# Second expert layer of a transformer block: index copies two blocks ahead, paddings at fixed places below each expert's rows

## The chip, the cores and the metric

The kernel runs on one core of a Trainium2 chip. The metric is the device time of one execution in microseconds (us). One core has TensorE (PE, matmuls and transposes), VectorE (DVE), ScalarE (ACT), GpSimd (POOL) and SyncE (SP, which here only issues transfers), each with its own instruction stream. They are ordered by semaphores alone.

## The reference, cut to what matters

4096 tokens (4 sequences of 1024) of width 512 pass through a first sparse expert layer, a gated linear attention layer, a feed-forward layer (width 1408), and a second expert layer. The last part is what the change touches:

```
x   = x + attention_and_feed_forward(layernorm(x))
xn  = layernorm(x)                               # 4096 x 512
lg  = clip(xn @ gate_w.T, -50, 50)               # 8 experts
top_w, top_idx = top_k(lg, 2);  rw = softmax(top_w)
out = x + 0.5 * sum_k rw[k] * (xn @ M[top_idx[k]])   # M[e]: W.T plus the expert's sparse part
```

So every token has a first expert (k = 0) and a second one (k = 1), and each pair (k, expert) owns a list of tokens, 16 lists in all.

## The kernel before, in words

`feed_forward` does the feed-forward layer, and the second expert layer behind it. Tokens come in 8 spans of 512. In span s, PE does 11 steps f of gate, up and down matmuls, and the routing of span s - 1 is laid between these steps. SP is written out span by span: it loads `rows`, waits for `added`, stores the span before to `out` (L1635) and loads the transposed input of the next span with `load_h` (L1608).

The routing of a span (`take_stats`, `norm`, `choose`, `place` on DVE) gives each token its row in `slots`, a DRAM buffer in which pair `ke` of the 16 owns REGION = 4224 rows from row `ke * REGION` on. `counts[:, :, 0]` holds the next free row of each list. POOL then scatters the normed rows, each 514 or 515 words with the token's number and its weight beside the 512 values, by indirect transfers (L1703), four for k = 0 and four for k = 1 per span. They count up `gone`, and in the last span `gone_last[0]` and `gone_last[1]`.

After the last span, DVE builds two tables of 78 blocks of 128 rows (39 for each k, HALF = 39): `te`, the expert of each block, and `tb`, the block's first row in `slots`. Blocks are numbered along the lists. The rows behind the last row of a list have to be filled with a padding whose token number is 4096, which the indirect transfers skip. Before the change, `pad` (L1601) writes 128 such rows (from the spare rows at `SPARE`) behind each list, 8 of them issued by SP and 8 by ACT, once DVE has written `pad_i` (L1951).

Then the block loop runs over n = 0 to 77 with RING = 6 buffers. The step for block n, by engine:

- SP, `load(n)` (L1669): reads the row from the table, waits until the scatter of block n - 6 has landed (`sent_out`), and loads 128 rows of `slots` into `xt`. Block 0 waits beforehand for both tables (`tab_s`), for `gone_last[0]` and for `pads[0]`; block 39 for `gone_last[1]` and `pads[1]`.
- PE, `expert(n)`: four transposes of block n + 1 (L2103, `turn_x`), then 12 matmuls of block n into `ps_y` (L796).
- ACT, `take_x` (L1805): copies the transposed block to `xE[..][0]` (high half).
- DVE, `add(n)`: `take_index(n + 3)` (L1982, waits for `xt` of block n + 3 and for the scatter of block n - 3), `take_x_low(n + 1)` (L1976, the low half, which the matmuls of block n + 1 wait for), then the weighted sum `cur = ps_y * gate + cur` (L1994).
- POOL, `step(n)`: the gather of block n + 2 from `out` into `cur` (L1711, waits for the index), then the scatter of block n to `out` (L1717, waits for the sum).

At n = 38 POOL waits until every scatter has landed before it gathers blocks 39 and 40, since k = 1 reads rows that k = 0 wrote.

Of the kernel before, what the change touches and what calls it, by code (L numbers as in the profile page):

```python
# [17 lines left out]
I32 = mybir.dt.int32  # L18
ALU = mybir.AluOpType
# [3 lines left out]
P = 128  # L23
# [3 lines left out]
TOK = B * T  # L27
NT = TOK // P
E = 8
# [6 lines left out]
REGION = TOK + P  # L36
# [11 lines left out]
class Phase:  # L48
# [17 lines left out]
    def sb(self, name, shape, dt=F32):  # L66
        return self.ctx.enter_context(self.nc.sbuf_tensor(f"{self.name}_{name}", shape, dt))
# [4 lines left out]
    def sem(self, name):  # L72
        self.sems.append(self.nc.alloc_semaphore(f"{self.name}_{name}"))
        return self.sems[-1]
# [21 lines left out]
def bc(ap, axis, n):  # L96

    a = ap.unsqueeze(axis)
    shape = list(a.shape)
    shape[axis] = n  # L100
    return a.broadcast_to(shape)
# [1375 lines left out]
def feed_forward(nc, cst, arena, h2T, norm_w, w_gate, w_up, w_down, base, out, gate_w, slots, m_store):  # L1477
# [10 lines left out]
    SPARE = 2 * E * REGION  # L1488
    HALF = (TOK + E * (P - 1)) // P
    RING = 6  # L1490
    LEAD, AHEAD = 2, 3
    assert 2 * HALF % RING == 0 and HALF % RING == RING // 2
    with Phase(nc, "ff", recycle=True) as ph:
        sb, sem = ph.sb, ph.sem
# [39 lines left out]
        far, w0 = sb("far", [P, TS]), sb("w0", [P, TS])  # L1534
        token = sb("token", [P, NT], I32)
        region = sb("region", [P, 2 * E])
        count_i, pad_i = sb("count_i", [P, 2 * E], I32), sb("pad_i", [P, 2 * E], I32)
        blocks, blocks_to, one_e = (sb(n, [P, 2 * E]) for n in ("blocks", "blocks_to", "one_e"))
        blk, te, tb, past = (sb(n, [P, 2, HALF]) for n in ("blk", "te", "tb", "past"))
        tile_tab = sb("tile_tab", [1, 2, 2 * HALF], I32)  # L1540
# [19 lines left out]
            sem(n) for n in ("turned", "copied", "multiplied", "taken", "scored", "clipped", "chose", "counted", "placed", "vec"))  # L1560
        end, far_s, m_in, spare_s, blank, tab_s, pad_rows = (
            sem(n) for n in ("end", "far", "m_in", "spare", "blank", "tab", "pad_rows"))
        gone_last = [sem(f"gone_last{k}") for k in range(2)]
# [25 lines left out]
        def spans(eng, body):  # L1589
# [3 lines left out]
            with eng.Fori(0, NSP // 2 - 1) as pair:  # L1593
                for s in range(2):
                    body(pair * 2 + (s + 2), s)

        def pad(eng, k, part):

            for ke in range(k * E + part, (k + 1) * E, 2):
                row = eng.snap(eng.value_load(pad_i[0:1, ke:ke + 1], min_val=0, max_val=(2 * E - 1) * REGION + TOK))  # L1600
                eng.dma_start(slots[bass.ds(row, P), :], slots[SPARE:SPARE + P, :]).then_inc(pads[k], 16)  # L1601

        with nc.Block() as block:
            @block.sync
            def _(sp):
                def load_h(s, u):
                    wait(sp, up_s, (s - 1) * NF)
                    sp.dma_start(hh[u][:].bitcast(F32), h2T[:, :, :, s * SPAN:(s + 1) * SPAN]).then_inc(h_in[u], 16)  # L1608
# [3 lines left out]
                for f in range(NF):  # L1612
# [3 lines left out]
                    st = bt[f % 2]  # L1616
# [11 lines left out]
                for s in range(NSP):  # L1628
                    u = s % 2
                    wait(sp, x_out[u], (s - u) * 8)  # L1630
                    wait(sp, gone[u], (s // 2) * 2 * TS * 16)
                    sp.dma_start(rows[u], base_v[s]).then_inc(b_in[u], 16)
                    if s > 0:
                        sp.wait_ge(added, s)
                        sp.dma_start(out_v[s - 1], rows[1 - u]).then_inc(x_out[1 - u], 16)  # L1635
                        if s < NSP - 1:
                            load_h(s + 1, 1 - u)
                done = (NSP - 1) * NF
                last_chunk = [((e + 1) * 2 * KC * D - 1) // CHUNK_F for e in range(E)]
# [9 lines left out]
                for e in range(E):  # L1649
                    if last_chunk[e] >= NF - 1:  # L1650
                        fetch(e)
                sp.wait_ge(pad_rows, 1)
                sp.wait_ge(spare_s, 16)
                for k in range(2):
                    pad(sp, k, 0)
                sp.wait_ge(gone[0], NSP // 2 * 2 * TS * 16)
# [20 lines left out]
            def _(pool):  # L1677
# [3 lines left out]
                          allow_small_or_imprecise_dtypes=True).then_inc(made, 1)  # L1681
                pool.iota(region[:], pattern=[[REGION, 2 * E]], base=0, channel_multiplier=0,
                          allow_small_or_imprecise_dtypes=True).then_inc(made, 1)
                pool.iota(blk[:], pattern=[[0, 2], [1, HALF]], base=0, channel_multiplier=0,
                          allow_small_or_imprecise_dtypes=True).then_inc(made, 1)
                pool.iota(token[:], pattern=[[P, NT]], base=0, channel_multiplier=1).then_inc(made, 1)
                pool.memset(past[:, 0, :], float(-SPARE)).then_inc(made, 1)
                pool.memset(past[:, 1, :], float(E * REGION - SPARE)).then_inc(made, 1)
                pool.wait_ge(made, 8)
                for kc in range(KC):  # L1690
# [48 lines left out]
            def _(act):  # L1739
# [54 lines left out]
                for f in range(3, 10):  # L1794
                    route(NSP - 1, f)
                act.wait_ge(pad_rows, 1)
                act.wait_ge(spare_s, 16)
                for k in range(2):
                    pad(act, k, 1)
                act.wait_ge(up_s, NSP * NF)  # L1800
# [12 lines left out]
            def _(dve):  # L1813
# [31 lines left out]
                st.chain(dve.memset(keep[:, :, 0:1], 0.0))  # L1845
                dve.wait_ge(made, 12)
                st.chain(dve.tensor_copy(counts[:, :, 0], region[:]))
# [102 lines left out]
                last = counts[:, :, 0]  # L1950
                dve.tensor_copy(pad_i[:], last).then_inc(pad_rows, 1)  # L1951
                st.chain(dve.tensor_tensor(blocks[:], last, region[:], ALU.subtract))
                st.chain(dve.tensor_scalar(count_i[:], blocks[:], float(P - 1), None, ALU.add))
                st.chain(dve.tensor_scalar(count_i[:], count_i[:], 7, None, ALU.logical_shift_right))
                st.chain(dve.tensor_copy(blocks[:], count_i[:]))
                for k in range(2):
                    half = slice(k * E, (k + 1) * E)
                    st.chain(dve.tensor_tensor_scan(blocks_to[:, half], one_e[:, half], blocks[:, half], 0.0, ALU.mult, ALU.add))
                for k in range(2):
                    some = slice(k * E, (k + 1) * E - 1)  # L1960
                    st.chain(dve.tensor_tensor(over[:, k], bc(blk[:, k], 1, E - 1), bc(blocks_to[:, some], 2, HALF), ALU.is_ge))
                    st.chain(dve.tensor_reduce(te[:, k], over[:, k].rearrange("p e j -> p j e"), AX.X, ALU.add))
                    st.chain(dve.tensor_tensor(over[:, k], over[:, k], bc(blocks[:, some], 2, HALF), ALU.mult))
                    st.chain(dve.tensor_reduce(tb[:, k], over[:, k].rearrange("p e j -> p j e"), AX.X, ALU.add))
                dve.tensor_copy(tile_tab[:, 0, :], te[0:1].rearrange("p k j -> p (k j)")).then_inc(tab_s, 1)
                st.chain(dve.tensor_tensor(tb[:], blk[:], tb[:], ALU.subtract))
                st.chain(dve.scalar_tensor_tensor(out=tb[:], in0=tb[:], scalar=float(P), in1=past[:], op0=ALU.mult, op1=ALU.add))
                st.chain(dve.scalar_tensor_tensor(out=tb[:], in0=te[:], scalar=float(REGION), in1=tb[:], op0=ALU.mult, op1=ALU.add))
                for k in range(2):
# [4 lines left out]
                def take_x_low(n, r):  # L1974
                    dve.wait_ge(x_high, n + 1)
                    dve.tensor_tensor(xE[r % 2][1], ps_X[r % 2], xE[r % 2][0].bitcast(F32), ALU.subtract).then_inc(x_low, 1)  # L1976

                def take_index(n, r, q):
                    dve.wait_ge(xt_in[r], q * 16 + 16)
                    wait(dve, sent_out[r], q * 16)  # L1980
                    dve.sem_inc(ordered, 1)
                    dve.tensor_copy(idx[r][:], xt[r][:, D + 1:D + 2].bitcast(I32)).then_inc(idx_in, 1)  # L1982

                def add(n, r, q, k):
                    m = n + AHEAD
                    if not isinstance(n, int) or m < 2 * HALF:
                        take_index(m, (r + AHEAD) % RING, q + (r + AHEAD) // RING)
                    m = n + 1
                    if not isinstance(n, int) or m < 2 * HALF:
                        take_x_low(m, (r + 1) % RING)  # L1990
                    dve.wait_ge(y_made, n + 1)
                    dve.wait_ge(cur_in[r], q * 16 + 16)
                    gate = xt[r][:, D + 2:D + 3] if k == 0 else xt[r][:, 0:1]
                    dve.scalar_tensor_tensor(out=cur[r], in0=ps_y[r], scalar=gate.bitcast(F32), in1=cur[r],  # L1994
                                             op0=ALU.mult, op1=ALU.add).then_inc(summed, 1)
                for n in range(AHEAD):
                    take_index(n, n, 0)
# [4 lines left out]
            def _(pe):  # L2002
# [60 lines left out]
                def body(s, u):  # L2063
                    first = isinstance(s, int) and s == 0
                    wait(pe, h_in[u], (s - u) * 8 + 16)
                    for f in range(NF):
# [19 lines left out]
                        elif not first:  # L2086
                            down(g - 1, NF - 1, False, True)
                pe.wait_ge(made, 12)
                spans(pe, body)
# [101 lines left out]
```

## Time and profile before

| what | us |
|---|---|
| median of 3 runs (2314.81 to 2315.26) | 2314.82 |
| the profiled execution | 2316.05 |
| its span, first to last instruction | 2314.4 |
| PE busy over the span | 1995.9 (86%) |
| DVE busy | 1065.5 (46%) |
| ACT busy | 647.9 (28%) |
| POOL busy | 621.1 (27%) |
| DMA traffic over the span | 293.50 MB |

The profiled execution is one run with the profiler on. Its own time lies 1.65 us above its span, which holds what is around the first and the last instruction, and 1.23 us above the median of the runs. "L1703" is line 1703 of the kernel before. "SPq", "ACTq" and "POOLq" are the queues on which an engine issues transfers.

### The profile page before, as it was taken

What the parts mean: (1) busy time and instruction counts of PE and PEld (TensorE: products, weight loads), DVE (VectorE), ACT (ScalarE), POOL (GpSimd) and SP (SyncE); (2) the same over time, 40 slices, a digit from 0 to 9 for tenths busy, and PEclk for the clock granted to TensorE, in tenths of its full rate; (3) what the DMA queues carried; (4) which work ended last, traced back from release to release, by engine and by line L of the source; (5) the groups of instructions that cost most, each with busy time, mean ns of one, the idle gap of its engine ahead of it and who ended that gap; (6) DMA issues with size and microseconds to landing.
All of it is one profiled execution on the core that took longest, in us unless ns stands there. A gap on an engine that the chain in (4) does not pass through costs nothing. (4 is left out here: it accounts for less than half of the span.)

```text
span 2314.4 us, 35176 instructions
## 1 busy us (share of the span) xinstructions
PE 1995.9 (86%) x10969; PEld 1594.0 (69%) x10970; DVE 1065.5 (46%) x2340; ACT 647.9 (28%) x1204; POOL 621.1 (27%) x689
## 2 busy tenths in 40 slices
PE   6514299985999999999959999999999999389997
PEld 4302188864888888888738877877777877367776
DVE  5528722215777777777635322313232231434443
ACT  1204333334444444444324221211211111111111
POOL 0673211112333333333210000101011010246554
PEclk9757599997999999999969999999999999689999
DMA  5365577754222222222134202203031125667674
GB/s 204 93 200 195 180 245 244 245 182 132 74 83 82 82 86 85 84 85 85 42 118 136 92 15 96 87 23 110 1 110 56 55 74 207 221 212 210 179 215 147
DMA packets 168912, 293.50 MB, mean 127 GB/s; under 512 B 26065, under 2 KB 71314, under 8 KB 167852
## 3 DMA queue, kind: packets, MB, share of 16 engines
q1 hardware_dynamic: 130996, 189.28, 26.0%
q0 software_dynamic: 37568, 100.90, 13.2%
q10 hardware_dynamic: 256, 2.11, 0.3%
q8 instruction: 56, 0.92, 0.2%
q14 instruction: 36, 0.29, 0.0%
HBM read 165.27 MB, written 138.49 MB: 131 GB/s over the span
## 5 line engine op out<-in xcount | busy, mean ns | idle before, releaser
L796 PE MATMUL ff_ps_g<-ff_hh,arena 128*128 128x512 f32 x1056 | 270.5, 405 | 16.5 <-DMA ff_hh<-h2T 11.4
L796 PE MATMUL ff_acc<-arena,ff_aT 128*128 128x512 f32 x1056 | 260.9, 396 | 0.0
L796 PE MATMUL ff_ps_u<-ff_hh,arena 128*128 128x512 f32 x1056 | 260.7, 395 | 0.0
L1928 DVE TENSOR_TENSOR ff_act<-ff_ps_u,ff_sg 128x512 f32<-128x512 f32 x88 | 60.9, 692 | 419.4 <-PE ff_ps_u L796 350.0
L796 PEld LDWEIGHTS ff_ps_g<-ff_hh,arena 128*128 128x128 f32 x1056 | 197.5, 191 | 65.2 <-issue 20.6
L796 PEld LDWEIGHTS ff_ps_u<-ff_hh,arena 128*128 128x128 f32 x1056 | 198.6, 188 | 48.7
L796 PEld LDWEIGHTS ff_acc<-arena,ff_aT 128*128 128x128 f32 x1056 | 198.5, 188 | 48.3
L796 PE MATMUL e_ps_y<-M,e_xT 128*128 x864 | 218.0, 402 | 2.1 <-issue 1.1
L1703 POOL DMA_INDIRECT slots<-ff_bt,ff_sent x64 | 62.1, 970 | 535.6 <-DVE ff_sent L1917 518.5
L796 PEld LDWEIGHTS e_ps_y<-M,e_xT 128*128 128x128 f32 x864 | 159.1, 190 | 34.8 <-issue 4.0
L796 PE MATMUL ff_acc<-arena,ff_hh 128*128 x624 | 159.6, 405 | 6.0 <-DVE ff_hh L1976 5.6
L796 PEld LDWEIGHTS ff_acc<-arena,ff_hh 128*128 128x128 f32 x624 | 114.8, 190 | 31.8 <-issue 8.0
L887 DVE TENSOR_TENSOR e_xT<-e_ps_T,e_xT 128x512 fp32r<-128x512 f32 x72 | 49.8, 692 | 186.2 <-ACT e_xT L894 186.2
L1789 ACT CAST ff_aT<-ff_act 128x512 fp32r<-128x512 f32 x88 | 54.7, 621 | 277.2 <-DVE ff_act L1928 241.5
L1786 ACT ACTIVATE ff_sg<-ff_ps_g 128x512 f32<-128x512 f32 x88 | 52.6, 598 | 254.1 <-PE ff_ps_g L796 254.0
L796 PE MATMUL at_ps_four<-at_w,at_ogT 128*128 128x512 f32 x384 | 98.6, 407 | 3.5 <-DVE at_ogT L1319 3.5
L796 PE MATMUL at_ps_qk<-at_w,at_hT 128*128 128x512 f32 x384 | 98.0, 404 | 1.5 <-DVE at_state L1309 1.3
L796 PE MATMUL at_ps_zg<-at_w,at_hT 128*128 128x512 f32 x384 | 99.2, 407 | 0.0
L796 PE MATMUL at_ps_four<-at_w,at_hT 128*128 128x512 f32 x384 | 97.7, 402 | 0.0
L1931 DVE TENSOR_TENSOR ff_aT<-ff_act,ff_aT 128x512 fp32r<-128x512 f32 x88 | 61.0, 693 | 75.0 <-ACT ff_aT L1789 75.0
L1132 POOL DMA_INDIRECT at_yk<-routed,at_idx x64 | 80.6, 1259 | 36.2 <-POOL at_idx L1128 26.4
L796 PEld LDWEIGHTS at_ps_four<-at_w,at_ogT 128*128 128x128 f32 x384 | 74.7, 195 | 22.3 <-DVE at_ogT L1319 4.2
(361 smaller groups left out, 3273.1 us busy)
## 6 DMA issues: line engine op xcount, KB each, us to landing
ff_hh<-slots SPq DMA_DIRECT2D x78, 257.0 KB, 3.2
e_xt<-dispatched SPq DMA_DIRECT2D x72, 256.0 KB, 2.7
routed<-e_yt SPq DMA_DIRECT2D x72, 256.0 KB, 2.1
m_store<-M POOLq DMA_DIRECT2D x64, 256.0 KB, 2.8
h2T<-at_h2T SPq DMA_DIRECT2D x32, 512.0 KB, 3.5
ff_hh<-h2T SPq DMA_DIRECT2D x8, 2048.0 KB, 10.2
arena<-m_store SPq DMA_DIRECT2D x8, 2048.0 KB, 8.4
table<-sp_zero SPq DMA_DIRECT2D x4, 2048.0 KB, 19.0
```

The source lines that it names most:

```text
L796: m = pe.matmul(out, lhs[a], rhs[b], start=first and n == 0, stop=last and n == 2)
L887: dve.tensor_tensor(xT[u][1][:], ps_T[u][:], xT[u][0][:].bitcast(F32), ALU.subtract).then_inc(low, 1)
L1132: pool.indirect_dma_start(yk[k][u][:], None, routed, bass.IndirectOffsetOnAxis(ap=idx[u][:, k:k + 1], axis=0)).then_inc(y_in[u], 16)
L1703: pool.indirect_dma_start(slots, bass.IndirectOffsetOnAxis(ap=sent[u][:, k, t:t + 1], axis=0), src[:, t, 1 - k:1 - k + ROW], None).then_in ...
L1786: act.activation(sg[:], ps_g[:], ACT.Silu).then_inc(silu_s, 1)
L1789: act.copy(aT[b][0][:], act_f[:]).then_inc(high, 1)
L1928: dve.tensor_tensor(act_f[:], ps_u[:], sg[:], ALU.mult).then_inc(act_s, 1)
L1931: dve.tensor_tensor(aT[b][1][:], act_f[:], aT[b][0][:].bitcast(F32), ALU.subtract).then_inc(low, 1)
```

## The change

Two edits, both in `feed_forward`.

First, the order in DVE's step: the low half of block n + 1 is taken first, and behind it the index of block n + 2 (no longer n + 3, ahead of the low half). Ahead of the loop two indices are taken in place of three.

Second, the paddings. Each list starts 128 rows higher (`region` has base P), and the 128 rows below it, at `ke * REGION`, are filled from the spare rows by SP in spans 1 and 2, eight transfers each, behind `load_h`. Function `pad`, `pad_i` and `past` are gone, and so are the waits of SP and ACT for `pad_rows`. Blocks are cut from the last row of a list downwards, so that the last block of a list reaches down into the padding. The table needs a jump between lists for this (`leap`), made with two more operations; three operations on 78 elements become one on 78 and two on 39.

```
-    LEAD, AHEAD = 2, 3
+    LEAD = 2
@@ SP, spans
+                    if s in (1, 2):
+                        for ke in range((s - 1) * E, s * E):
+                            sp.dma_start(slots[ke * REGION:ke * REGION + P, :], slots[SPARE:SPARE + P, :]).then_inc(pads[s - 1], 16)
@@ SP, after the last span
-                sp.wait_ge(pad_rows, 1)
-                sp.wait_ge(spare_s, 16)
-                for k in range(2):
-                    pad(sp, k, 0)
@@ POOL
-                pool.iota(region[:], pattern=[[REGION, 2 * E]], base=0, channel_multiplier=0,
+                pool.iota(region[:], pattern=[[REGION, 2 * E]], base=P, channel_multiplier=0,
-                pool.memset(past[:, 0, :], float(-SPARE)).then_inc(made, 1)
-                pool.memset(past[:, 1, :], float(E * REGION - SPARE)).then_inc(made, 1)
@@ ACT
-                act.wait_ge(pad_rows, 1)
-                act.wait_ge(spare_s, 16)
-                for k in range(2):
-                    pad(act, k, 1)
@@ DVE, tables
-                dve.tensor_copy(pad_i[:], last).then_inc(pad_rows, 1)
+                st.chain(dve.tensor_tensor(leap[:, 0:2 * E - 1], last[:, 1:], last[:, 0:2 * E - 1], ALU.subtract))
+                st.chain(dve.scalar_tensor_tensor(out=leap[:, 0:2 * E - 1], in0=blocks[:, 0:2 * E - 1], scalar=float(P),
+                                                  in1=leap[:, 0:2 * E - 1], op0=ALU.mult, op1=ALU.add))
...
-                    st.chain(dve.tensor_tensor(over[:, k], over[:, k], bc(blocks[:, some], 2, HALF), ALU.mult))
+                    st.chain(dve.tensor_tensor(over[:, k], over[:, k], bc(leap[:, some], 2, HALF), ALU.mult))
...
-                st.chain(dve.tensor_tensor(tb[:], blk[:], tb[:], ALU.subtract))
-                st.chain(dve.scalar_tensor_tensor(out=tb[:], in0=tb[:], scalar=float(P), in1=past[:], op0=ALU.mult, op1=ALU.add))
-                st.chain(dve.scalar_tensor_tensor(out=tb[:], in0=te[:], scalar=float(REGION), in1=tb[:], op0=ALU.mult, op1=ALU.add))
+                st.chain(dve.scalar_tensor_tensor(out=tb[:], in0=blk[:], scalar=float(-P), in1=tb[:], op0=ALU.mult, op1=ALU.add))
+                for k in range(2):
+                    st.chain(dve.tensor_scalar(tb[:, k], tb[:, k], last[:, k * E:k * E + 1], float(-P - SPARE), ALU.add, ALU.add))
@@ DVE, add(n, r, q, k)
-                    m = n + AHEAD
-                    if not isinstance(n, int) or m < 2 * HALF:
-                        take_index(m, (r + AHEAD) % RING, q + (r + AHEAD) // RING)
                     m = n + 1
                     if not isinstance(n, int) or m < 2 * HALF:
                         take_x_low(m, (r + 1) % RING)
+                    m = n + LEAD
+                    if not isinstance(n, int) or m < 2 * HALF:
+                        take_index(m, (r + LEAD) % RING, q + (r + LEAD) // RING)
...
-                for n in range(AHEAD):
+                for n in range(LEAD):
                     take_index(n, n, 0)
```

## Rows read from the trace of the kernel before

**Rows 1.** Page, head: the span.
```profile
span 2314.4 us, 35176 instructions
```
**Rows 2.** Stages: start:end, length, busy us of PE, PEld, DVE, ACT, POOL, PEclk, DMA share, GB/s.
```profile
1355.00:1445.00 90.00, 90.00 (x408) 71.66 (x407) 26.52 (x66) 18.07 (x29) 8.85 (x9) 1.00 0.20 71
...
2000.00:2003.00 3.00, 0.62 (x3) 0.52 (x3) 2.00 (x11) 0.84 (x1) 0.00 (x0) 0.50 0.00 0
...
2018.00:2021.00 3.00, 0.00 (x0) 0.00 (x0) 0.00 (x0) 0.00 (x0) 0.00 (x0) 0.50 1.07 308
...
2050.00:2100.00 50.00, 47.90 (x235) 38.52 (x236) 22.29 (x45) 8.21 (x14) 29.54 (x29) 1.00 0.71 205
```
**Rows 3.** Timeline, gap before the block loop: start, length, engine, line, operation.
```profile
2007.25 0.17 DVE L1951 CAST ff_pad_i<-ff_counts 128x16 int32<-128x16 f32 x1
...
2008.40 11.65 SPq L1601 DMA_DIRECT2D slots<-slots  x8
...
2011.51 0.96 POOL L1703 DMA_INDIRECT slots<-ff_bt,ff_sent  x1 [0.30 <-issue]
...
2014.93 0.19 DVE L1972 TENSOR_SCALAR ff_tile_tab<-ff_tb 1x78 int32<-1x78 f32 x1
...
2025.39 33.05 SPq L1669 DMA_DIRECT2D ff_hh<-slots  x11
...
2031.91 0.15 DVE L1982 COPY ff_idx<-ff_hh 128x1 int32<-128x1 int32 x1 [16.79 <-DMA ff_hh<-slots]
...
2034.19 4.37 PE L796 MATMUL ff_acc<-arena,ff_hh 128*128 x12 [1.05 <-DVE ff_hh L1976]
```
**Rows 4.** PE's timeline in the block loop; in brackets idle time before, and its releaser.
```profile
2038.69 1.64 PE L796 MATMUL ff_acc<-arena,ff_hh 128*128 x6
...
2171.39 3.03 PE L796 MATMUL ff_ps_T<-arena,ff_hh 128*128 x12
...
2177.72 5.48 PE L796 MATMUL ff_ps_r<-arena,ff_hh 128*128 x12 [3.01 <-DVE ff_hh L1976]
...
2183.47 3.22 PE L796 MATMUL ff_acc<-arena,ff_hh 128*128 x12
...
2295.79 3.02 PE L796 MATMUL ff_acc<-arena,ff_hh 128*128 x12
...
2298.95 3.03 PE L796 MATMUL ff_ps_T<-arena,ff_hh 128*128 x12
2301.82 2.96 PE L796 MATMUL ff_ps_r<-arena,ff_hh 128*128 x12
```
**Rows 5.** Waits 2034 to 2306 us: us in total, times, longest.
```profile
DVE ff_idx L1982 <- DMA ff_hh<-slots: 98.7, 66, 3.4
```
**Rows 6.** Timeline, block 2: sum on DVE, then its scatter on POOL.
```profile
2041.86 3.02 PE L796 MATMUL ff_acc<-arena,ff_hh 128*128 x12
...
2044.92 0.75 DVE L1994 SCALAR_TENSOR_TENSOR ff_bt<-ff_acc,ff_hh,ff_bt 128x512 f32<-128x512 f32 x1 [1.55 <-PE ff_acc L796]
...
2046.59 1.01 POOL L1717 DMA_INDIRECT out_dram<-ff_bt,ff_idx  x1 [0.80 <-issue]
```
**Rows 7.** Landing times: gathers and scatters of `out`, then the loads L1669.
```profile
DMA to landing us min/median/max: 2.1/3.7/4.8
...
DMA to landing us min/median/max: 2.6/3.2/6.4
```
**Rows 8.** Chain of waits: a slow round of blocks 60 and 66 (start, us, what).
```profile
2249.26 4.34 DMA out_dram<-ff_bt,ff_idx
...
2253.76 4.18 DMA ff_hh<-slots
```
**Rows 9.** Landing times of the routing's scatters L1703, 1480 to 1580 us.
```profile
DMA to landing us min/median/max: 2.7/3.0/3.8
```
**Rows 10.** POOL's timeline, a stretch in which it is behind.
```profile
2122.95 1.02 POOL L1717 DMA_INDIRECT out_dram<-ff_bt,ff_idx  x1 [0.30 <-DVE ff_idx L1982]
2124.27 1.02 POOL L1711 DMA_INDIRECT ff_bt<-out_dram,ff_idx  x1 [0.31 <-issue]
```

More of the change, by code:

```diff
@@ L1536, in feed_forward @@
         region = sb("region", [P, 2 * E])
-        count_i, pad_i = sb("count_i", [P, 2 * E], I32), sb("pad_i", [P, 2 * E], I32)
+        count_i = sb("count_i", [P, 2 * E], I32)
         blocks, blocks_to, one_e = (sb(n, [P, 2 * E]) for n in ("blocks", "blocks_to", "one_e"))
-        blk, te, tb, past = (sb(n, [P, 2, HALF]) for n in ("blk", "te", "tb", "past"))
+        blk, te, tb = (sb(n, [P, 2, HALF]) for n in ("blk", "te", "tb"))
+        leap = sb("leap", [P, 2 * E])
         tile_tab = sb("tile_tab", [1, 2, 2 * HALF], I32)
@@ L1560, in feed_forward @@
             sem(n) for n in ("turned", "copied", "multiplied", "taken", "scored", "clipped", "chose", "counted", "placed", "vec"))
-        end, far_s, m_in, spare_s, blank, tab_s, pad_rows = (
-            sem(n) for n in ("end", "far", "m_in", "spare", "blank", "tab", "pad_rows"))
+        end, far_s, m_in, spare_s, blank, tab_s = (
+            sem(n) for n in ("end", "far", "m_in", "spare", "blank", "tab"))
         gone_last = [sem(f"gone_last{k}") for k in range(2)]
@@ L1595, in spans @@
                     body(pair * 2 + (s + 2), s)
[L1597 to L1601, printed above, removed]
         with nc.Block() as block:
@@ L1686, in _ @@
                 pool.iota(token[:], pattern=[[P, NT]], base=0, channel_multiplier=1).then_inc(made, 1)
-                pool.memset(past[:, 0, :], float(-SPARE)).then_inc(made, 1)
-                pool.memset(past[:, 1, :], float(E * REGION - SPARE)).then_inc(made, 1)
-                pool.wait_ge(made, 8)
+                pool.wait_ge(made, 6)
                 for kc in range(KC):
@@ L1845, in _ @@
                 st.chain(dve.memset(keep[:, :, 0:1], 0.0))
-                dve.wait_ge(made, 12)
+                dve.wait_ge(made, 10)
                 st.chain(dve.tensor_copy(counts[:, :, 0], region[:]))
@@ L2087, in body @@
                             down(g - 1, NF - 1, False, True)
-                pe.wait_ge(made, 12)
+                pe.wait_ge(made, 10)
                 spans(pe, body)
```

## The prediction

> **What bounds the kernel now.** I read the head of the page first (span 2314.4 us [rows 1]) and then the table by stage. In the feed-forward spans PE is busy for 90.00 of 90 us at granted clock 1.00, while the DMA share is 0.20 [rows 2]: nothing there can be won by this change. Two places at the end are different.
>
> The first is the gap before the block loop. From 2018 to 2021 us no compute engine does anything, yet the DMA share is 1.07 [rows 2]. The timeline says why [rows 3]: the paddings are issued from 2008.40, SP's first load of a block only at 2025.39, its rows are there at 2031.91, and PE's first expert matmul starts at 2034.19. The block table was ready at 2014.93 + 0.19 = 2015.12, ten microseconds before that first load; between them lies only the wait for scatters and paddings. The expert matrices are not what is late: the DMA engines stood still from 2000 to 2003 us [rows 2].
>
> The second is the block loop itself, 78 blocks. PE is its busiest engine, but with 47.90 of 50 us and not 50 [rows 2]. Its timeline gives the pace when nothing holds it up: starts at 2295.79 and 2298.95, so 3.155 us per block (12 matmuls and 4 transposes, rounded between these rows) [rows 4]. From the first start, 2034.19 [rows 3], to the last, 2301.82 [rows 4], it takes 267.63 us. Split up:
> - first interval 2034.19 to 2038.69, mostly at the granted clock 0.50 (1.2 of 2.4 GHz) that stood over the gap before [rows 2]: 4.50;
> - last interval without transposes, 2298.95 to 2301.82: 2.87;
> - 75 intervals at 3.155: 236.6;
> - the change from k = 0 to k = 1: 2171.39 to 2183.47 is 12.08 for two intervals, so 12.08 - 6.31 = 5.8, and about 0.2 in the next one: 6.0 [rows 4];
> - what is left: 267.63 - 4.50 - 2.87 - 236.6 - 6.0 = 17.7 us. These are recurring stalls.
>
> Whose they are: DVE waits 98.7 us in 66 waits, for rows of `slots`, in front of the index copy [rows 5]. Most of this costs nothing, but in the order of before the low half of block n + 1 stands behind the index of block n + 3, and PE waits for the low half.
>
> **Why the order matters: the budget of a round.** Let s(n) be the start of block n's matmuls. For block 2, s = 2041.86, the sum begins at 2044.92 and takes 0.75, the scatter starts at 2046.59 = s + 4.73 [rows 6]. From a scatter's start to the landing of the load that reuses its buffer takes 3.7 + 3.2 + about 0.2 of SP = 7.1 us by the medians [rows 7]; a slow round took 2249.26 to 2253.76 + 4.18 = 8.7 [rows 8].
> Before: the index of block n + 3 needs the scatter of block n - 3. To keep PE at its pace, the low half (0.7, estimated like the 0.75 of the sum) must start by s(n) + 2.3 or so, that is the rows must be in by s(n) + 2.1 = s(n - 3) + 11.6. The scatter starts at s(n - 3) + 4.73, which leaves 6.9 us for a round that takes 7.1 to 8.7. So it stalls in about every round, by 0 to 2 us. That is the 17.7 us.
> After: the index of block n + 2 needs the scatter of block n - 4, and stands behind the low half. It must be ready by the time DVE wants to do the sum, s(n) + 3.0, and for POOL (gather before scatter, see below) by about s(n) + 2.2. The budget is 12.62 + 2.2 - 4.73 = 10.1 us, against 7.1 and 8.7. The path over PE is no shorter: the transposes of block n + 6 stand in front of the matmuls of block n + 5, at s(n) + 15.5, so 10.8 us from the scatter. No round seen would reach either.
>
> **The change, part by part.**
>
> *Start of the loop.* SP will wait for three things. (a) The four scatters of k = 0: the last starts at 2011.51 [rows 3]; such a scatter lands after a median of 3.0, 2.7 to 3.8 [rows 9], so 2014.5. (b) The paddings of k = 0: written 700 us earlier, no wait. (c) The tables: 2015.12 before. Two chained operations on 15 columns are added, the cast of `pad_i` goes, and three operations on 78 elements become one and two on 39. Small operations here take 0.17 and 0.19 [rows 3]; I take +0.2 in all, between -0.1 and +0.7: 2015.3. From a table in SBUF to a transfer that uses it took from 2007.25 + 0.17 to 2008.40, 0.98 [rows 3]. So the first load is issued at 2016.3. It lands after 3.2 (median; 2.6 to 6.4 [rows 7], the 6.4 being the first load of before, with paddings still under way): 2019.5 instead of 2031.91. That is **-12.4 us**, with ends -13.1 and -9. Loads 1 and 2 follow it and DVE now needs two indices and not three before the first low half; I take nothing for it.
> The Trainium skill, page "DMA: Bandwidth & Descriptors", section "Queues, rings and completion order", says that an SDMA engine takes turns between the queues with work, a packet at a time. The k = 1 scatters (until 2018 or so) would then share the engines with the first load, whose 257 KB would take about twice their pure transfer time; from 308 GB/s [rows 2] that is an estimate of 0.8 us more, so -11.6 in place of -12.4. No row separates this.
>
> *The loop's order.* The recurring stalls go: **-17.7**. What is late next? Nothing but PE. POOL: a gather and a scatter take 1.32 to 1.33 each, start to start, when POOL is behind [rows 10], 2.65 per block, under 3.155. The gather of block n + 2 now waits for an index made only at about s(n) + 1.65; the scatter of n - 1 occupies POOL until s(n) + 2.6 anyway (4.73 - 3.155 + 1.01), so the gather moves little, and it has until the sum of block n + 2, s(n) + 9.3, to land, which it does at 2.9 + 3.7 = s(n) + 6.6. Behind the index copy on DVE stands only the sum of block n, and behind this on POOL its scatter. I keep 0.4 us for rounds slower than any seen: -17.3.
> First interval and tail (after 2301.82, 12.6 us of span) don't change. The change of k stays: scatter 38 must land, gather 39 must land. Block 40 will start earlier against it than before, by up to 0.4, which is then waited for: **+0.3**.
>
> *Paddings in spans 1 and 2.* 16 transfers behind `load_h`, whose data is wanted a whole span (some 90 us) later; behind them on SP stands the next span's `rows` load, also far ahead of its use. The DMA share there is 0.20 [rows 2]. **0**, hidden by the spans' own PE time. If that cover failed, it would cost what the engines need for them: from 2008.40 to at most 2031.91 before, shared with scatters and first loads, so up to 20 us. A gain there is excluded, PE has no gap. ACT's eight issues and waits vanish from an engine that was idle: 0.
>
> *Blocks cut downwards.* As many blocks, as many real rows; a load starts at any row instead of at multiples of 128. Its 2056-byte rows already began at all offsets. 0, between -0.5 and +0.5.
>
> **Sum.** 2316.05 - 12.4 - 17.3 + 0.3 = 2286.65 for an execution like the profiled one; the runs' median lies 1.23 lower: 2285.4.
>
> **Rivals.**
> - *The ring is still too slow* (A). If a round of scatter, load, index, gather, scatter takes longer than four blocks (12.6 us), the loop follows it and not PE. It takes 7.1 + about 1.0 (index to gather) + 1.33 = 9.4, in the slow case 11. For: everything is denser then, and two queues share the engines. Against: the 1.6 us left over in the slowest. If the stalls stay as they were, only the start is won: 2314.8 - 12.4 = 2302.4.
> - *The start is held by something else* (B): the k = 0 scatters landing late, or the first loads. Then only the loop's gain shows: 2314.8 - 17.3 = 2297.5.
> - *POOL becomes the bound, slower than before* (C). The scatter starts 0.92 after the sum's end (2045.67 to 2046.59 [rows 6]), and an index copy has a similar way to its gather. If POOL can't overlap these waits with the transfer before, then with both waits fresh in every block it needs 1.01 + 0.92 + 1.02 + 0.92 = 3.87 per block; over 76 blocks 54 us more than 3.155, so 2285.4 + 54 = 2339. It decides from 3.155 + 29.4 / 76 = 3.54 per block. Against: in rows 6 the gap before the scatter is 0.80 though the sum was done only 0.1 before the gather ended, so most of the 0.92 already passes beside the gather.
> - *It doesn't do what it says* (D): the first load waits no less and the index is not what held PE. Then 2315. Against: rows 3 and 5.
>
> **Chances.** Forecast 0.74, A 0.09, B 0.07, C 0.05, D 0.05. The forecast's own range is 2282 to 2292: 1 us for a faster landing and table, 2 for the unknown shares of stalls, upwards up to 3.4 for the first load and 3 for rounds that stall after all. With B and part of A: 2282 to 2299. About 0.2% (4.6 us) is what can be told from no change here. Faster 0.90, same 0.04, slower 0.06.
>
> **What would show it.** In the changed kernel's trace: the first load of a block issued at 2016 to 2017 us and the first expert matmul at about 2022; DMA share near 0.2 to 0.4 and PE still 1.00 busy in spans 1 and 2; in the loop, starts of PE 3.155 apart nearly everywhere but for the change of k, where two intervals take 12 us; DVE's waits for `slots` much shorter, and none of PE's waits on the low half outside the change of k; first to last start 250.6 us. It is wrong if PE waits for transposes (xt late), if POOL's gap before a scatter grows past 0.9 with the sum long done, or if the first load stays past 2018.

## The result and the profile after

The changed kernel takes 2287.86 us (median of 4 runs, 2286.44 to 2288.74), against 2314.82 (2313.58 to 2315.26) before: ratio 0.9884, 95% interval 0.9867 to 0.9901, so 27.0 us faster. Forecast were 2285.4 and 29.4 us.

The profiled execution took 2286.44 us with a span of 2284.8, 29.6 less than before. Three landmarks split it, each found in both traces: the start of the last span's first routing scatter, the start of the first expert matmul, and the start of the last one.

| stretch of the span, us | before | after | difference |
|---|---|---|---|
| up to the first routing scatter of the last span | 2007.64 | 2004.75 | -2.9 |
| from there to the first expert matmul | 26.55 | 15.74 | -10.8 |
| first to last start of a block's matmuls | 267.63 | 251.73 | -15.9 |
| from there to the end | 12.58 | 12.58 | 0.0 |

The first row has no cause in the change that a trace shows: 2.1 us of it are already there at about 707 us, in the attention layer, which is the same code. The other rows are the change: 10.8 + 15.9 = 26.7, against 27.0 between the runs' medians. The 29.6 of the profiled executions comes so close to the forecast of 29.4 only by the first row, that is by luck.

The page's head, and then the table by stage for three of the stages of [rows 2] (columns as there: start:end, length, busy us of each engine, granted clock of PE, DMA share, GB/s):
```profile
span 2284.8 us, 35091 instructions
```
```profile
1355.00:1445.00 90.00, 90.00 (x408) 71.67 (x407) 27.01 (x67) 17.45 (x28) 8.85 (x9) 1.00 0.26 94
...
2018.00:2021.00 3.00, 1.26 (x5) 1.07 (x6) 0.84 (x3) 1.17 (x2) 1.38 (x2) 0.50 0.94 281
2050.00:2100.00 50.00, 50.00 (x255) 40.72 (x254) 24.08 (x48) 9.38 (x16) 31.59 (x31) 1.00 0.78 228
```
In this stretch of the loop PE is busy 50.00 of 50 us (47.90 before). From 1355 to 1445, where eight of the paddings are written, it is still busy 90.00 of 90, at a DMA share of 0.26 instead of 0.20: 23 GB/s more over 90 us, which is the 2.1 MB of eight paddings.

The gap before the loop, as timeline, answering to [rows 3]:
```profile
2004.75 1.03 POOL L1695 DMA_INDIRECT slots<-ff_bt,ff_sent  x1 [18.23 <-DVE ff_sent L1905]
...
2005.20 0.18 DVE L1943 TENSOR_TENSOR ff_leap<-ff_counts 128x15 f32<-128x15 f32 x1
2005.41 0.17 DVE L1944 SCALAR_TENSOR_TENSOR ff_leap<-ff_blocks,ff_leap 128x15 f32<-128x15 f32 x1
...
2012.37 0.19 DVE L1962 TENSOR_SCALAR ff_tile_tab<-ff_tb 1x78 int32<-1x78 f32 x1
...
2013.97 6.40 SPq L1663 DMA_DIRECT2D ff_hh<-slots  x6
2017.16 0.57 PEld L2093 LDWEIGHTS ff_ps_g<-ident_r,ff_hh 128*128 128x128 f32 x4 [15.75 <-issue]
...
2019.50 0.75 PE L2093 MATMUL ff_ps_u<-ident_r,ff_hh 128*128 128x128 f32 x4 [1.59 <-DMA ff_hh<-slots]
...
2020.49 4.65 PE L796 MATMUL ff_acc<-arena,ff_hh 128*128 x12 [0.23 <-DVE ff_hh L1966]
```
The table is ready at 2012.56, 7.81 after the first scatter (before: 2015.12 - 2007.64 = 7.48). The first load is issued 1.41 later, not after a further ten. Block 0 is there at about 2017.2, but block 1 only at 2019.5, and two things stand behind the rows of block 1: PE transposes block 1 before it multiplies block 0, and DVE takes the index of block 1 (2019.59) before the low half of block 0, which is the wait that the trace puts last (0.23):
```profile
2019.59 0.15 DVE L1972 COPY ff_idx<-ff_hh 128x1 int32<-128x1 int32 x1 [2.25 <-DMA ff_hh<-slots]
2019.66 0.68 DVE L1966 TENSOR_TENSOR ff_hh<-ff_ps_g,ff_hh 128x512 fp32r<-128x512 f32 x1
```

The waits in the loop (who waited for whom, us in total, times, longest), answering to [rows 5]:
```profile
PE ff_ps_r L796 <- DVE ff_hh L1966: 4.0, 1, 4.0
...
DVE ff_idx L1972 <- DMA ff_hh<-slots: 1.8, 2, 1.5
```
DVE's 98.7 us in 66 waits have become 1.8 us in 2. PE's waits for the low half were 19 before, 15.6 us together:
```profile
PE ff_acc L796 <- DVE ff_hh L1976: 5.6, 11, 1.1
PE ff_ps_r L796 <- DVE ff_hh L1976: 5.1, 3, 3.0
PE ff_ps_T L796 <- DVE ff_hh L1976: 4.9, 5, 1.7
```
One is left in the loop, 4.0 us at the change from k = 0 to k = 1. PE's timeline there, answering to [rows 4]:
```profile
2148.41 3.03 PE L796 MATMUL ff_ps_T<-arena,ff_hh 128*128 x12
2151.28 0.46 PE L2093 MATMUL ff_ps_g<-ident_r,ff_hh 128*128 128x128 f32 x4
2155.78 5.23 PE L796 MATMUL ff_ps_r<-arena,ff_hh 128*128 x12 [4.05 <-DVE ff_hh L1966]
2160.84 0.46 PE L2093 MATMUL ff_ps_u<-ident_r,ff_hh 128*128 128x128 f32 x4
2161.14 3.02 PE L796 MATMUL ff_acc<-arena,ff_hh 128*128 x12
```
From 2148.41 to 2161.14 it is 12.73 us for two intervals (before: 12.08). Apart from that, from the first interval (4.79 us), from the last, which has no transposes (2.87), and from one of 4.00 us between the starts of blocks 60 and 61, every interval is between 3.14 and 3.19 us.

How long transfers take to land, from the page's list of issues (median us last) for the loads, and from the summary of the gathers and scatters of `out`, answering to [rows 7]:
```profile
ff_hh<-slots SPq DMA_DIRECT2D x78, 257.0 KB, 3.5
```
```profile
DMA to landing us min/median/max: 2.1/4.0/6.1
```
Both are 0.3 us longer than before (3.2 and 3.7), in a loop that moves the same in 16 us less.

The one late block outside the change of k is block 62, whose rows hold up PE in front of the matmuls of block 61. The chain of waits there (start, us, what):
```profile
2206.14 3.03 issue
...
2212.03 3.94 DMA out_dram<-ff_bt,ff_idx
...
2216.14 4.71 DMA ff_hh<-slots
...
2221.02 0.07 DVE ff_idx L1972
```
The sum of block 55 ended at 2206.00, and its scatter starts at 2209.40, 3.40 later and not 0.92: a delay of POOL's own ("issue": nothing that the profile shows). POOL then runs behind with 1.32 us per transfer, so the scatter of block 56 starts only at 2212.03. After a slow landing (3.94 + 4.71, with 0.17 between them 8.8) the rows of block 62 are there. PE's interval is 0.85 us too long: the transposes of block 62 start at 2220.90, only 0.07 behind the pace, but the matmuls of block 61 follow 1.06 later and not 0.28. For the rest of this 1.06 the trace names the sum of block 60, for which the program doesn't make them wait, so its cause isn't shown.

The delay is no chance event. The scatter of block 55 starts 3.40 or 3.41 us after its sum in the kernel before, in the changed one and in nine of the runs below, and in the other two (late_k1 and both_new) it is that of block 61, one turn of the six-block loop later, with 3.40. Block 23 starts 2.12 to 2.16 after its sum in all thirteen.

### The profile page after: what moved, and what is told of

The parts are those of the page before. It is cut to its first block and busy times, and to the rows that moved or that the text cites. A ratio compares the mean times of both kernels' runs of the same rounds, so it can differ in the third digit from the quotient of the medians.

```text
span 2284.8 us, 35091 instructions
## 1 busy us (share of the span) xinstructions
PE 1991.9 (87%) x10969; PEld 1592.2 (70%) x10970; DVE 1065.1 (47%) x2341; ACT 648.2 (28%) x1204; POOL 620.9 (27%) x687
## 6 DMA issues: line engine op xcount, KB each, us to landing
ff_hh<-h2T SPq DMA_DIRECT2D x8, 2048.0 KB, 10.5
```

## Experiments

Each was timed in five rounds against the kernel before, half_before and half_after in three. Chips differ by some us between the three sets, so the ratio to the kernel before is what compares. "Gap" is from the last span's first routing scatter to the first expert matmul, "loop" from the first to the last start, both from the one profiled execution.

| kernel | median us | before on that chip | ratio (95%) | gap | loop |
|---|---|---|---|---|---|
| before | | 2314.82 | 1 | 26.55 | 267.63 |
| changed | 2287.86 | 2314.82 | 0.9884 (0.9867 to 0.9901) | 15.74 | 251.73 |
| pads_only | 2304.43 | 2314.70 | 0.9958 (0.9945 to 0.9972) | 16.06 | 271.18 |
| order_only | 2295.80 | 2314.70 | 0.9926 (0.9913 to 0.9940) | 25.73 | 252.03 |
| three_behind | 2292.29 | 2314.70 | 0.9903 (0.9888 to 0.9919) | 16.38 | 260.32 |
| two_front | 2285.94 | 2314.70 | 0.9875 (0.9859 to 0.9890) | 15.47 | 252.10 |
| half_before | 2305.57 | 2315.86 | 0.9957 (0.9943 to 0.9971) | 27.00 | 259.06 |
| half_after | 2260.87 | 2315.86 | 0.9752 (0.9736 to 0.9768) | 15.75 | 227.18 |
| pads_four | 2286.49 | 2315.86 | 0.9868 (0.9851 to 0.9884) | 15.59 | 251.86 |
| early_low | 2284.42 | 2315.86 | 0.9858 (0.9842 to 0.9875) | 15.72 | 249.82 |
| early_low2 | 2284.93 | 2318.60 | 0.9858 (0.9842 to 0.9874) | 15.83 | 249.48 |
| late_k1 | 2285.14 | 2318.60 | 0.9859 (0.9843 to 0.9876) | 14.21 | 251.44 |
| both_new | 2282.96 | 2318.60 | 0.9850 (0.9834 to 0.9866) | 14.14 | 248.42 |

### Each edit alone

**pads_only**, the changed kernel with DVE's order of before:
```
                 def add(n, r, q, k):
+                    m = n + AHEAD                      # AHEAD = 3
+                    if not isinstance(n, int) or m < 2 * HALF:
+                        take_index(m, (r + AHEAD) % RING, q + (r + AHEAD) // RING)
                     m = n + 1
                     if not isinstance(n, int) or m < 2 * HALF:
                         take_x_low(m, (r + 1) % RING)
-                    m = n + LEAD                       # 2
-                    if not isinstance(n, int) or m < 2 * HALF:
-                        take_index(m, (r + LEAD) % RING, q + (r + LEAD) // RING)
...
-                for n in range(LEAD):
+                for n in range(AHEAD):
                     take_index(n, n, 0)
```


> The changed kernel with DVE's order of before (three indices ahead of the first low half, then the index of block n + 3 in front of the low half of block n + 1); the paddings as changed. My theory: the two edits are additive, the paddings are worth the 10.8 us that the start of the loop got shorter in the trace (from the first routing scatter of the last span to the first expert matmul: 26.55 before, 15.74 after), and the recurring stalls of some 16 us stay: 2287.9 + 16 = 2304, loop from first to last start 265 to 268 us. Rival (the paddings also cost in spans 1 and 2, and the order gains more than the trace says): above 2308. Rival (stalls in the loop came from padding traffic or block alignment): below 2295.

Measured: 2304.43, 10.3 below before; gap 16.06, loop 271.18. The start's gain is there (10.5 of 10.8), the stalls too; the loop is 3.6 us longer than before and above the 265 to 268 expected, in the one profiled execution. DVE's wait for the rows of `slots` in the loop:
```profile
DVE ff_idx L1972 <- DMA ff_hh<-slots: 101.5, 62, 3.9
```

**order_only**, the kernel before with that hunk the other way round (and two indices ahead of the loop).

> The kernel before with only DVE's order changed (low half first, then the index of block n + 2); paddings and block table as before. My theory: only the loop gets faster, first to last start about 252 us, the first load stays behind the paddings: 2314.8 - 16 = 2299. Rival (the stalls of the loop were due to where blocks are cut or to padding traffic): above 2310.

Measured: 2295.80, 18.9 below before; gap 25.73, loop 252.03. The same wait here:
```profile
DVE ff_idx L1982 <- DMA ff_hh<-slots: 1.5, 2, 1.2
```
So the stalls had nothing to do with paddings or with where blocks are cut. The two edits add up: 10.3 + 18.9 = 29.2 against 27.0 for both, within what the intervals leave (about 3 us each). By the traces the gap is 10.0 to 10.5 us shorter with the paddings (order_only to changed, before to pads_only), and the loop 15.6 to 19.5 shorter with the order (before to order_only, pads_only to changed).

### Distance or order

**three_behind**: the changed kernel with `AHEAD = 3` for the index, behind the low half (and three indices ahead of the loop).

> The changed kernel, but the index of block n + 3 (not n + 2) behind the low half. This tells the distance from the order. The index of n + 3 needs the scatter of n - 3, and the scatter of n stands behind it on DVE: a round is scatter to load landed 7.3, index 0.15, sum 0.75, 0.92 to the scatter, 9.1 us for 3 blocks, 3.04 per block against PE's 3.155. My theory: it just holds at the median and stalls in slow rounds (8.7 + 1.8 = 10.5 against 9.5), but PE is held only where the sum is over 2 us late: 0 to 5 us slower than the changed kernel, 2288 to 2293. Rival (only the place behind the low half matters, not the distance): exactly the changed kernel, 2288. Rival (only the distance matters): as pads_only, 2304.

Measured: 2292.29, 4 us slower than the changed kernel by the ratios; loop 260.32, half way back to before, with 60 waits for rows of `slots`:
```profile
DVE ff_idx L1972 <- DMA ff_hh<-slots: 94.3, 60, 4.6
```
**two_front**: the changed kernel with the index of n + 2 in front of the low half.
```
+                    m = n + LEAD
+                    if not isinstance(n, int) or m < 2 * HALF:
+                        take_index(m, (r + LEAD) % RING, q + (r + LEAD) // RING)
                     m = n + 1
                     ...
-                    m = n + LEAD
-                    ...
```


> The changed kernel, but the index of block n + 2 in front of the low half of block n + 1. The index needs the scatter of n - 4, so the budget for scatter, landing and load is 10.0 us against 7.1 to 8.8 seen. My theory: the distance alone removes the stalls: 2288, within 2 us of the changed kernel. Rival (only the order matters): as pads_only, 2304. The prologue has the index of block 1 ahead of the first low half in both.

Measured: 2285.94; loop 252.10, the same as the changed kernel within 0.4 us. So the distance alone is enough: an index taken two blocks ahead waits for the scatter of four blocks ago, one taken three ahead for that of three ago. The order by itself is worth about 11 us while the distance is three (260.32 against the 271.18 of pads_only, which differs in nothing else), and nothing that could be measured once it is two. The time of three_behind is within the 0 to 5 us expected. Its profiled execution, the slowest of its four (2295.75), lost 8.6 us of loop, and its trace shows why so much can go: scatters and gathers land after a median of 3.9 us and loads after 3.4 (3.7 and 3.2 in [rows 7]). A round of three blocks is then 3.9 + 3.4 + 0.2 + 0.15 + 0.75 + 0.92 = 9.3 us, only just under three paces of PE (9.47), so a round slower than the medians is late.

### What bounds the loop when PE doesn't

**half_after** and **half_before**, the changed kernel and the one before with the same edit:
```
-                    for kc in range(KC):
+                    for kc in range(2):
                         op = split_matmul(pe, ps_y[r].unsqueeze(1), [xE[r % 2][h][:, kc, :] for h in range(2)],
```


> The changed kernel with only 6 of the 12 matmuls of each block of the second expert loop (the inner sum runs over two of the four quarters of the width; the rest is left out), so that PE needs some 1.7 us per block in place of 3.155 and the loop shows what bounds it next. By my theory of the round: scatter to load landed 7.1 to 7.3, index 0.15 and 1.0 to the gather, 1.33 to the scatter, 9.7 us for 4 blocks = 2.4 per block; POOL's gather and scatter take 2.65 per block when it is behind. So POOL bounds it at 2.65 to 2.8: first to last start 77 x 2.7 = 208 plus about 6 for the change of k, 214, and 2288 - 38 = 2250. Rival C of the prediction (POOL can't hide its waits, 3.87 per block): it would be as slow as the changed kernel or slower, 2288. Rival (PE bound has nothing to do with it, the ring sets 3.155 by chance): 2285 or more.

> The kernel before with the same 6 of 12 matmuls per block left in. In its order the sum of block n stands behind the index of n + 3, which needs the scatter of n - 3: 7.3 + 0.15 + low half 0.7 + sum 0.75 + 0.92 = 9.8 us for 3 blocks, 3.27 per block whatever PE does, against 3.47 on average with all matmuls. My theory: it gains little, first to last start 77 x 3.27 + 6 = 258 against 267.6, so about 2305; the difference to half_after is 55 us, much more than the 27 between the full kernels. Rival (the stalls come from PE's own transposes or clock): it gains as much as half_after, to about 2275.

half_before came out as the round of three blocks says: 2305.57, loop 259.06, 3.36 per block with the change of k. With half of the matmuls gone, only 10 us are won: the loop of before took most of its pace from its round of transfers. half_after: 2260.87 where 2250 was expected, loop 227.18, 2.95 per block: 32 us less in the loop between the two, not the 44 expected. POOL is the bound most of the time: 120 of the 155 intervals between its transfers are 1.32 us or little more, but the other 35 are longer than that by 27.8 us together. Its waits in the loop, and the landing times of its gathers and scatters:
```profile
DVE ff_idx L1972 <- DMA ff_hh<-slots: 36.6, 30, 2.4
...
DVE ff_bt L1984 <- DMA ff_bt<-out_dram,ff_idx: 17.6, 14, 7.6
...
DMA to landing us min/median/max: 2.1/4.3/5.4
```
Landing takes 4.3 and 3.8 (loads), so the round of four is 4.3 + 3.8 + 0.2 + 0.15 + 1.0 + 1.33 = 10.8 by this estimate, 2.7 per block, as long as POOL's 2.65. That the two take turns, and so add up to 2.95, fits these waits, but no run separates them. POOL's timeline in it, where the 1.32 us per transfer follow on each other:
```profile
2081.17 1.02 POOL L1703 DMA_INDIRECT ff_sg<-out_dram,ff_idx  x1 [0.30 <-issue]
2082.49 1.02 POOL L1709 DMA_INDIRECT out_dram<-ff_bt,ff_idx  x1 [0.30 <-issue]
2083.81 1.02 POOL L1703 DMA_INDIRECT ff_act<-out_dram,ff_idx  x1 [0.31 <-issue]
```
So rival C of the prediction (3.87 per block on POOL) is out: at 2.95 per block POOL's waits pass beside the transfer before.

### Are the paddings really free

**pads_four**: to each of the eight padding transfers of spans 1 and 2 three more are added, into a buffer that nothing reads.
```
+                        for ke in range((s - 1) * 3 * E, s * 3 * E):
+                            sp.dma_start(scratch[ke * P:ke * P + P, :], slots[SPARE:SPARE + P, :]).then_inc(pads[s - 1], 16)
...
-                sp.wait_ge(pads[0], 16 * E)
+                sp.wait_ge(pads[0], 64 * E)
```


> The changed kernel with four times as many padding transfers in spans 1 and 2 (32 each in place of 8; the added ones write 128 rows each to a buffer of their own that nothing reads). My theory: they are hidden, 2288, within 2 us of the changed kernel. They add 24 issues of 0.75 us on SP and 6.3 MB per span, before the next rows of the base are loaded some 60 us later. Rival (the eight per span cost something that the trace hides in noise): three times that cost more, so over 2291 if the eight cost 1 us or more together.

Measured: 2286.49, ratio 0.9868; no slower. The stages in its spans 1 and 2:
```profile
1300.00:1355.00 55.00, 55.00 (x253) 44.00 (x252) 16.80 (x34) 10.49 (x18) 1.02 (x1) 1.00 0.59 211
1395.00:1450.00 55.00, 55.00 (x249) 43.87 (x248) 17.08 (x35) 10.06 (x17) 1.05 (x1) 1.00 0.65 235
```
The DMA share there is 0.59 and 0.65, and PE is busy 55.00 of 55 us in both. Even four times as much is hidden.

### What is left: the change of k, and the first loads

**early_low** and **early_low2**: at block 39, DVE takes the low half of block 41 (of 41 and 42) before it waits for the gather of block 39.
```
-                    if not isinstance(n, int) or m < 2 * HALF:
+                    if not isinstance(n, int) or m < 2 * HALF and not HALF + 1 < m <= HALF + 3:   # HALF + 2 in early_low
                         take_x_low(m, (r + 1) % RING)
...
+                    if isinstance(n, int) and n == HALF:
+                        for m in range(HALF + 2, HALF + 4):      # HALF + 3 in early_low
+                            take_x_low(m, m % RING)
                     dve.wait_ge(y_made, n + 1)
                     dve.wait_ge(cur_in[r], q * 16 + 16)
```


> The changed kernel, but at block 39 (first of k = 1) DVE also takes the low half of block 41 before it waits for the gather of block 39. In the changed kernel block 41's matmuls start 7.37 after those of block 40 (4.05 idle, waiting for this low half), and run partly at the low clock (the next two intervals are 4.00 and 4.52). My theory: PE does one block more while the gather is on its way, so its idle time falls from about 4.2 to 1.0 us and the clock stays at its high level: the three intervals take 3.155 x 3 + 1.0 = 10.5 in place of 15.9, that is 5 us less, 2283. Rival (POOL's way from the last scatter of k = 0 over the gathers to the sums is what counts, PE catches up anyway): no change, 2288.

> As early_low, but DVE takes the low halves of blocks 41 and 42 before it waits for the gather of block 39. With one block ahead PE still idled 2.23 us there (4.05 in the changed kernel) and the clock still fell, so that the next two intervals took 4.6 us or so in place of 3.155. My theory: with two blocks ahead PE has 6.3 us of work for a hole of 4.05 + 3.155 = 7.2 minus its start, idles under 1 us and keeps the high clock: the intervals 40 to 43 take 12.6 to 13.5 in place of 19.0 and the loop from first to last start some 246 (251.7 in the changed kernel, 249.8 with one block). Time 2282. Rival (the hole just moves on, because the sums and scatters of k = 1 are late by it): loop 250, 2284.4 as with one block.

early_low: 2284.42, loop 249.82, 1.9 less than the changed kernel. The three intervals from block 40 to block 43 take 13.46 us in place of 15.89, not the 10.5 expected. PE waits at block 42 now, 2.23 in place of 4.05:
```profile
2153.55 3.03 PE L796 MATMUL ff_ps_r<-arena,ff_hh 128*128 x12
2156.42 0.46 PE L2096 MATMUL ff_ps_u<-ident_r,ff_hh 128*128 128x128 f32 x4
2159.11 4.60 PE L796 MATMUL ff_acc<-arena,ff_hh 128*128 x12 [2.23 <-DVE ff_hh L1966]
```
early_low2: 2284.93, loop 249.48: as its rival said, the hole moves on. PE waits in small pieces, and the last of them is for rows of `slots`:
```profile
2159.78 3.05 PE L796 MATMUL ff_acc<-arena,ff_hh 128*128 x12 [0.48 <-DVE ff_hh L1966]
2163.71 0.54 PE L2096 MATMUL ff_ps_u<-ident_r,ff_hh 128*128 128x128 f32 x4 [0.87 <-DMA ff_hh<-slots]
2165.06 4.60 PE L796 MATMUL ff_acc<-arena,ff_hh 128*128 x12 [0.81 <-DVE ff_bt L1987]
```
The likely reason, argued and not tested: the sums and scatters of blocks 39 to 41 wait for the same gathers, so the ring is late by what PE gained.

**late_k1**: the last span's four k = 1 scatters are issued behind the first two gathers (two), and behind the scatters of blocks 2 and 4.
```
+                def late(t):
+                    pool.indirect_dma_start(slots, bass.IndirectOffsetOnAxis(ap=sent[1][:, 1, t:t + 1], axis=0),
+                                            bt[0][:, t, 0:ROW], None).then_inc(gone_last[1], 16)
...
                     scatter(n, r, q, k)
+                    if isinstance(n, int) and n in (2, 4):
+                        late(n // 2 + 1)
...
                 for n in range(LEAD):
                     gather(n, n, 0, 0)
+                for t in range(2):
+                    late(t)
```


> The changed kernel, but the four scatters of k = 1 of the last span are issued behind the first two gathers (two of them) and behind the scatters of blocks 2 and 4 (one each), not ahead of the loop. In the changed kernel load 0 is issued 1.41 us after the table, and load 1 lands 5.5 us after load 0 was issued, which costs PE about 1 us against the trace of before. If it is the company of the k = 1 scatters on the DMA engines that slows the first loads, they land after 3.2 instead of 3.2 and 4.1 us, and the first matmul starts 0.5 to 1 us earlier: 2287. If it is SP's way from one load to the next (1.39 us apart), nothing changes at the start. Rival: POOL, with four more transfers in blocks 0 to 4, falls behind and the loop loses 1 to 3 us: 2289 to 2291.

Measured: 2285.14; gap 14.21 against 15.74, loop 251.44. The start of its loop:
```profile
2012.76 5.92 SPq L1663 DMA_DIRECT2D ff_hh<-slots  x6
2015.49 0.15 DVE L1980 COPY ff_idx<-ff_hh 128x1 int32<-128x1 int32 x1 [3.90 <-DMA ff_hh<-slots]
...
2017.08 0.15 DVE L1980 COPY ff_idx<-ff_hh 128x1 int32<-128x1 int32 x1 [1.44 <-DMA ff_hh<-slots]
```
Block 0 lands 2.7 us after its issue (3.2 in the changed kernel), block 1 4.3 after that issue (5.6), all by DVE's index copies. SP's second issue comes 1.16 us after its first (1.39), so some 0.2 us of the second difference is SP's and some 1.1 the company on the DMA engines. The first load is issued 1.17 after the table (1.41).

**both_new**, the two together:

> early_low2 and late_k1 together. By additivity 2281 to 2282.

Measured: 2282.96, ratio 0.9850, against 2281 to 2282 expected; gap 14.14, loop 248.42, 4.9 us below the changed kernel by the traces. The ratio's interval ends just below that of the changed kernel (0.9866 and 0.9867). But the two were timed in different sets, and pads_four, which can't be faster than the changed kernel by its edit, came out 0.0016 lower in its set. So by the timed runs alone a gain is likely, and its size is open.

## Why the prediction was right, point by point

- **The gap.** Forecast -12.4, measured -10.8. That the first load waited for the paddings was right, and the new last wait is the table, as forecast (2012.56). Two terms were too small. From the table to the first load I took 0.98 from the first padding of before; it was 1.41 (0.4 us). And "I take nothing" for the loads behind the first: block 1 came 2.3 us after block 0, its transposes on PE and its index on DVE stand ahead of block 0's matmuls, and these began 3.3 after block 0's rows and not 2.3 (1.0 us). The landing of block 0, 3.2, was as forecast, the added table work 0.3 in place of 0.2. late_k1 shows where 0.8 of this 1.0 came from: without the k = 1 scatters it is 2.5. The sentence on the Trainium skill's rule ("DMA: Bandwidth & Descriptors", "Queues, rings and completion order": an engine takes turns between queues) had the sign and about the size, -11.6 in place of -12.4: taking the scatters away brought 0.5 us on block 0 and some 1.1 on block 1. It put the price on the first load alone, where most of it fell on the second.
- **The loop.** Forecast -17.3 and +0.3, measured -15.9, so 1.1 less. The budget argument held: the changed kernel's loads land after 3.5 us and its scatters and gathers after 4.0, so the round is 7.7, over the 6.9 that the old order had and under the 10.1 of the new. 0.85 us went in front of block 61. There the round itself (8.8 us) was like the prediction's slow round (8.7), but its scatter started 2.0 us behind s(n) + 4.73, and 8.8 + 2.0 is the whole 10.8 us that the prediction had given to the path over PE. The late scatter of block 55 was in the trace of before too, 3.40 us after its sum, and its budget, which took every scatter to start on time, left it out. The first interval took 4.79 against 4.50.
- **The order.** I gave both parts of the edit one price. The runs separate them: the distance gives the whole gain, and with it the place behind the low half is worth nothing that could be measured (252.10 against 251.73). The prediction's own budget says so when it is worked out for two_front (10.0 us), which it did not do.
- **The change of k.** Forecast +0.3, measured +0.5: the three intervals from block 40 to block 43 take 15.89 us (2148.41 to 2164.30) against 15.43 (2171.39 to 2186.82). PE idles longer, 4.05 against 3.01, the way the sentence on block 40 said, but by 1.0 us and not by up to 0.4; part of it comes back in the intervals behind.
- **Paddings in spans 1 and 2.** Forecast 0; pads_four shows 0 for three times as much on top.
- **Rivals.** A (the ring is still too slow) is out at full matmuls, and is what comes next: with half of them the ring and POOL hold PE at 2.95 per block. B and D are out by the trace (first load at 2013.97, loop 15.9 us shorter), C by half_after. Of the signs of being wrong one showed in part: PE's transposes waited for rows once, at block 62.

## What to carry to other kernels

In a ring of buffers, count how many blocks back the scatter lies that a wait needs, and compare (blocks x pace) with the round of transfer, landing and reload; here one block more of distance (3.155 us on a budget of 6.9) turned 17 us of stalls into one. Measure that round in the loop itself: it was 7.1, 7.7 and 8.3 us in three kernels with the same transfers, the longer the shorter the loop (268, 252 and 227 us). Filler that doesn't depend on data can be given a fixed place, and then written where the DMA engines have little to do (share 0.20 here).

## What was not expected of the hardware

- Landing times of the same indirect transfers: median 3.7 us in the kernel before (DMA share 0.71), 4.0 in the changed one (0.78), 4.3 in half_after; the loads 3.2, 3.5 and 3.8.
- TensorE's granted clock at the change of k. In early_low PE had been idle for only 2.23 us and the clock then was 0.63 on average over the 4.60 us of the next block (between the levels of 1.2 and 2.4 GHz); in early_low2 it was idle for 0.87 and 0.81 us with 0.54 us of transposes between them, and the next block also took 4.60 us, at 0.64 (table by stage of early_low2, columns as in [rows 2]):
```profile
2163.00:2165.00 2.00, 0.54 (x4) 0.40 (x4) 1.07 (x4) 0.59 (x1) 1.39 (x3) 1.00 0.48 152
2165.00:2169.70 4.70, 4.64 (x15) 3.67 (x16) 0.75 (x3) 0.00 (x0) 3.78 (x4) 0.64 0.82 266
```
  At full clock a block takes 3.05 us, so such a stall cost about 1.5 us on top of itself. It doesn't always: in both_new PE was idle for 0.97 and 0.68 us before and behind such transposes, and the next block ran at the full clock (1.00):
```profile
2162.25 3.05 PE L796 MATMUL ff_acc<-arena,ff_hh 128*128 x12 [0.68 <-DVE ff_bt L1995]
```
  Nor did the stall of 1.68 us at block 4 of the kernel before lower it (the next 12 matmuls took 3.05). What decides between these cases stays open.
- POOL starts two scatters of the loop late, block 23's by 1.2 us and block 55's by 2.5 (0.92 is the usual way from the sum), with nothing in the profile that it waits for. They are the same scatters in every kernel, but for block 61 in place of 55 where late_k1's edit to POOL's stream is in (late_k1's trace):
```profile
2224.87 1.01 POOL L1713 DMA_INDIRECT out_dram<-ff_bt,ff_idx  x1 [3.33 <-DVE ff_bt L1992]
```
  So the delay belongs to a place in POOL's own stream of instructions and not to the traffic of the moment; its cause stays open.
